# Vision tower on eight cores: the last chunk of the first embedding multiplied natively in float32, variances in three steps, and new orders of work on the engines

**Profiler page.** One profiled execution on the slowest core, in us unless ns is written; L12 is line 12 of the kernel. 1 busy time (PEld: TensorE's weight loads), 2 busy tenths in 40 slices (PEclk: granted clock), 3 DMA queues, 4 the chain that ended last, 5 costly groups with the idle time before them and its releaser, 6 DMA issues. The chain is left out here.

```text
span 122.6 us, 2138 instructions; the slowest of 8 cores (121.6 to 122.6 us)
## 1 busy us (share of the span) xinstructions
PE 108.4 (88%) x671; PEld 101.2 (83%) x671; DVE 96.6 (79%) x269; ACT 66.7 (54%) x163; POOL 45.7 (37%) x50
## 2 busy tenths in 40 slices
PE   6948879992977999999999999998998979979970
PEld 6637769991966999999999999997987968969960
DVE  0179969999981393996764898999999798999961
ACT  4024082490333055289990189858479889495310
POOL 5200021946099861233000003336392558910070
PEclk9999999999999999999999999999999999999997
DMA  2999999930003000020200000000000002110133
GB/s 62 229 279 286 320 310 335 321 129 0 0 1 50 0 0 5 1 53 1 50 0 5 0 3 0 5 0 0 0 0 0 3 0 71 65 65 3 57 130 140
DMA packets 5170, 9.13 MB, mean 74 GB/s; under 512 B 514, under 2 KB 3368, under 8 KB 5160
## 3 DMA queue, kind: packets, MB, share of 16 engines
q1 hardware_dynamic: 5160, 9.01, 24.1%
HBM read 7.40 MB, written 1.61 MB: 73 GB/s over the span
## 5 line engine op out<-in xcount | busy, mean ns | idle before, releaser
L550 POOL TENSOR_TENSOR rstd_shift<-var_epsY,minus_half 98x4 f32<-98x4 f32 x4 | 5.0, 1258 | 23.2 <-DVE var_epsY L673 23.2
L496 POOL TENSOR_TENSOR gate<-gate,h2T 128x392 f32<-128x392 f32 x5 | 6.0, 1208 | 12.4 <-DVE gate L735 12.4
L279 POOL TENSOR_TENSOR hL<-hT,hH 128x392 fp32r<-128x392 f32 x4 | 4.2, 1058 | 16.9 <-DVE hH L273 11.9
L888 PE MATMUL bank<-hT,q 128*98 128x98 f32 (+1 forms) x64 | 9.7, 297 | 0.0
L909 PE MATMUL bank<-PT,ht 98*128 98x196 f32 (+1 forms) x64 | 9.5, 301 | 0.0
L909 PEld LDWEIGHTS bank<-PT,ht 98*128 98x128 f32 x64 | 9.3, 191 | 0.0
L888 PEld LDWEIGHTS bank<-hT,q 128*98 128x98 f32 x64 | 8.3, 166 | 0.2
L273 ACT ACTIVATE ht<-bank 98x512 f32<-98x512 f32 x5 | 2.9, 589 | 9.7 <-DVE statX L652 9.7
L545 POOL TENSOR_TENSOR rstd<-var_epsX,minus_half 98x4 f32<-98x4 f32 x4 | 4.9, 1224 | 8.5 <-DVE var_epsX L673 8.4
L780 PE MATMUL bank<-pat2H,WpH 128*128 128x392 f32 x16 | 6.0, 375 | 2.2 <-DVE pat2L L279 2.2
L584 ACT ACTIVATE P<-P,neg_max 98x98 f32<-98x98 f32 (+1 forms) x16 | 6.5, 412 | 2.2 <-DVE neg_max L702 2.1
(11 more groups left out here) (182 smaller groups left out, 382.9 us busy)
## 6 DMA issues: line engine op xcount, KB each, us to landing
pix<-in_x SPq DMA_DIRECT2D x6, 392.0 KB, 9.5
first<-in_first SPq DMA_DIRECT2D x6, 328.0 KB, 6.8
out<-gate SPq DMA_DIRECT2D x8, 196.0 KB, 1.9
first<-in_x SPq DMA_DIRECT2D x3, 392.0 KB, 8.5
row_x<-stored_line_x SPq DMA_DIRECT2D x3, 150.1 KB
qk<-in_attn_qk SPq DMA_DIRECT2D x1, 256.0 KB, 11.3
ov<-in_attn_ov SPq DMA_DIRECT2D x1, 256.0 KB, 11.7
first<-in_ffn_W_r SPq DMA_DIRECT2D x1, 256.0 KB, 8.5
```

The source lines that it names most:

```text
L496: eng.tensor_tensor(o, o, h2T[a][:, c, :], ALU.add).then_inc(result_done.sem(a, c), 1)
L550: pool.tensor_tensor(inverse, var_eps["Y"][a][:], minus_half[:], ALU.pow).then_inc(rstd_y.sem(a), 1)
L888: pe.matmul(bank("S", a, i)[0:TT, query_block(h)], q[a % Q_RING][:, c, qs], hT[a][:, c, ks], start=c == 0, stop=False)
```

**Old kernel.**

- time, median of 3 runs: 125.08 us (124.86 to 125.58)
- the profiled execution's own time: 124.7 us
- its span, slowest core (all cores): 122.6 us (121.6 to 122.6)
- granted clock, all cores: 0.978 to 0.995
- TensorE busy (PE): 108.4 us, 88%
- VectorE (DVE): 96.6 us, 79%
- ScalarE (ACT): 66.7 us, 54%
- GpSimd (POOL): 45.7 us, 37%

**Reference program.**

```python
# x: (64, 3, 224, 224); 196 patches of 16x16x3 = 768 numbers for each image; DIM = 256
y = einsum('npd,ed->npe', patches, W) + b
h = y + positional_embedding(256)
# attention, on layernorm(h)
scores = einsum('bsd,de,bte->bst', n, qk, n) / 16        # causal mask, softmax
h = h + einsum('bst,btd,de->bse', softmax(scores), n, ov)
# feed-forward, on layernorm(h)
x_prev = x shifted by one token
xr = mu_r * x + (1 - mu_r) * x_prev
xk = mu_k * x + (1 - mu_k) * x_prev
out = sigmoid(xr @ W_r.T) * (square(relu(xk @ W_k.T)) @ W_v.T)
h = h + out
```

**Patch.**

- Chunk 5 of the first pair's embedding is no longer split: TensorE multiplies it in float32 as it landed (FIRST_SPLIT). The low part of the weights of chunk 5 is still made, since the later pairs use it.
- `variance`, four dependent small operations in a row (six for the second layer norm), becomes three functions, which the order of VectorE now sets apart with other work between them.
- The table of engines, the orders of all four engines and the PSUM banks are new. The number of operations is otherwise unchanged. Among the moves: GpSimd has two low parts of patches (it had five) and none of the splits of weights 0 and 3; VectorE takes these; the first pair's two embeddings are both copied out by ScalarE, ahead of the patches of pair 1; the low part of the last patches of pair 2 goes from VectorE to GpSimd.

```diff
-FIRST_SPLIT = (1, 2, 3, 4, 5)
+FIRST_SPLIT = (1, 2, 3, 4)
...
-    "x2_normal": "vvaaaavvaaaaaaaa", "first_high": "-vvaav", "first_low": "-vvvvv", "wp_high": "vaavva", "wp_low": "gvvvvv",
-    "pat_high": "vaaaaaaaa", "pat_low": "vvvggvggg", "embed_T": "vaavvava", "ht_done": "vavaaava", "q_done": "vaaaaaaa",
+    "x2_normal": "vvaaaaaaaavvaavv", "first_high": "-avaa-", "first_low": "-vvvv-", "wp_high": "vvvvva", "wp_low": "vgvvvv",
+    "pat_high": "vavaaaaav", "pat_low": "vvvvggvvv", "embed_T": "aavavvaa", "ht_done": "aaaavvaa", "q_done": "aavavava",
...
         @block.gpsimd
-            wp_low_part(pool, 0); hidden_low(pool, 0, 1); patches_low(pool, 2, 0); patches_low(pool, 2, 1); rstd_of_x(0)
-            patches_low(pool, 3, 0); rstd_of_x(1); weight_low_part(pool, 0); patches_low(pool, 3, 1); weight_low_part(pool, 3)
-            patches_low(pool, 3, 2); hidden_low(pool, 1, 0); rstd_of_x(2); hidden_low(pool, 2, 0); rstd_of_x(3)
+            wp_low_part(pool, 1); patches_low(pool, 2, 1); patches_low(pool, 2, 2); ov_low_part(pool); rstd_of_x(0)
+            rstd_of_x(1); rstd_of_x(2); hidden_low(pool, 2, 0); hidden_low(pool, 2, 1); rstd_of_x(3); hidden_low(pool, 3, 0)
...
         @block.scalar
-            wp_high_part(act, 1); wp_high_part(act, 2); first_high_part(act, 3); first_high_part(act, 4); wp_high_part(act, 5)
-            patches_high(act, 1, 1); embedding(act, 0, 1); patches_high(act, 1, 2); hidden_high(act, 0, 0)
+            first_high_part(act, 1); first_high_part(act, 3); first_high_part(act, 4); wp_high_part(act, 5)
+            embedding(act, 0, 0); embedding(act, 0, 1); patches_high(act, 1, 1); hidden_high(act, 0, 1)
...
         @block.vector
-            def variance(a, v, stats, parts, made):
+            def variance_gap(a, v, stats, parts):
...
+            def variance_square(a, v, parts):
+                mean_gap = mean_gaps[v][a]
                 dve.wait_ge(*parts.done(a, 0))
                 dve.scalar_tensor_tensor(mean_gap[:], mean_gap[:], 0.25, mean_gap[:], ALU.mult, ALU.mult).then_inc(parts.sem(a), 1)
...
+            def variance(a, v, parts, made):
                 dve.wait_ge(*parts.done(a, 4 if v == "Y" else 2))
...
-            patches_low(dve, 1, 1); hidden_high(dve, 0, 1); chunk_sum(dve, 0); patches_low(dve, 1, 2); hidden_low(dve, 0, 0)
-            chunk_sum(dve, 1); statistics_x(0, 0); statistics_x(0, 1); statistics_x(0, 2); statistics_x(0, 3)
-            ht_part(dve, 0, 0); variance_x(0); embedding(dve, 1, 1); centre(0); patches_low(dve, 2, 2); centre(1)
-            statistics_x(1, 0); statistics_x(1, 1); statistics_x(1, 2); statistics_x(1, 3); ht_part(dve, 1, 0); variance_x(1)
...
+            chunk_sum(dve, 1); patches_high(dve, 1, 2); statistics_x(0, 1); patches_low(dve, 1, 2); patches_low(dve, 2, 0)
+            statistics_x(0, 2); statistics_x(0, 3); centre(0); embedding(dve, 1, 0); centre(1); variance_gap_x(0)
+            statistics_x(1, 0); variance_square_x(0); statistics_x(1, 1); variance_x(0); statistics_x(1, 2)
+            statistics_x(1, 3); patches_low(dve, 3, 0); variance_gap_x(1); embedding(dve, 2, 0); patches_low(dve, 3, 1)
...
         @block.tensor
-            embed(1, 0, 0); turn_h(0, 0); embed(1, 1, 0); turn_h(0, 1); embed(1, 0, 1); embed(1, 1, 1); embed(1, 2, 1)
-            mean_columns(0); mean_columns(1); embed(1, 2, 0); embed(2, 0, 1); embed(2, 0, 0, ht_done.done(0, 0)); turn_h(1, 0)
-            turn_h(1, 1); embed(2, 1, 0); embed(2, 2, 0); row_of_x(0); embed(2, 1, 1); embed(3, 0, 0); line_of_x(1)
+            embed(1, 0, 0); turn_h(0, 0); turn_h(0, 1); embed(1, 0, 1); embed(1, 1, 0); embed(1, 1, 1); mean_columns(0)
+            embed(1, 2, 1); mean_columns(1); embed(1, 2, 0); embed(2, 0, 1); embed(2, 1, 1); turn_h(1, 0); turn_h(1, 1)
+            embed(2, 0, 0); embed(2, 1, 0); embed(2, 2, 0); row_of_x(0); embed(2, 2, 1); embed(3, 0, 0); embed(3, 1, 0)
```

More of the change, by code:

```diff
@@ L74 @@
 ENGINES = {
-    "x2_normal": "vvaaaavvaaaaaaaa", "first_high": "-vvaav", "first_low": "-vvvvv", "wp_high": "vaavva", "wp_low": "gvvvvv",
-    "pat_high": "vaaaaaaaa", "pat_low": "vvvggvggg", "embed_T": "vaavvava", "ht_done": "vavaaava", "q_done": "vaaaaaaa",
[L77 to L81, removed]
+    "x2_normal": "vvaaaaaaaavvaavv", "first_high": "-avaa-", "first_low": "-vvvv-", "wp_high": "vvvvva", "wp_low": "vgvvvv",
+    "pat_high": "vavaaaaav", "pat_low": "vvvvggvvv", "embed_T": "aavavvaa", "ht_done": "aaaavvaa", "q_done": "aavavava",
+    "p_normal": "aaavvvvvavvavvvv", "pt_done": "vvvvaavvaavvaaaa", "z_high": "avvaaaaa", "prev_r": "aaaaaaaa",
+    "prev_k": "aaaaaaaa", "relu_done": "vvvavava", "kk_done": "avaaaaaa", "result_done": "vvgggvvv", "ov_high": "a",
+    "ov_low": "g", "added": "vv", "x_row_copied": "a", "x_line_copied": "vva", "w_high": "v-vaa", "w_low": "v-vvv",
+    "h_high": "vavavvvv", "h_low": "vvvvgggv", "r_high": "vaaavaav", "r_low": "gggvggvg", "k_high": "vaaavaaa",
+    "k_low": "ggvgggvv", "kk_high": "vvaaavaa", "kk_low": "ggvvvvvv",
 }
@@ L569, in _ @@
             pool.wait_ge(power_made, 1)
-            wp_low_part(pool, 0); hidden_low(pool, 0, 1); patches_low(pool, 2, 0); patches_low(pool, 2, 1); rstd_of_x(0)
-            patches_low(pool, 3, 0); rstd_of_x(1); weight_low_part(pool, 0); patches_low(pool, 3, 1); weight_low_part(pool, 3)
-            patches_low(pool, 3, 2); hidden_low(pool, 1, 0); rstd_of_x(2); hidden_low(pool, 2, 0); rstd_of_x(3)
[L573 to L576, removed]
+            wp_low_part(pool, 1); patches_low(pool, 2, 1); patches_low(pool, 2, 2); ov_low_part(pool); rstd_of_x(0)
+            rstd_of_x(1); rstd_of_x(2); hidden_low(pool, 2, 0); hidden_low(pool, 2, 1); rstd_of_x(3); hidden_low(pool, 3, 0)
+            rstd_of_y(0); rstd_of_y(1); r_low_part(pool, 0, 0); k_low_part(pool, 0, 0); k_low_part(pool, 0, 1)
+            r_low_part(pool, 0, 1); rstd_of_y(2); kk_low_part(pool, 0, 0); k_low_part(pool, 1, 1); r_low_part(pool, 1, 0)
+            kk_low_part(pool, 0, 1); rstd_of_y(3); k_low_part(pool, 2, 0); k_low_part(pool, 2, 1); r_low_part(pool, 2, 0)
+            r_low_part(pool, 2, 1); result(pool, 1, 0); result(pool, 1, 1); r_low_part(pool, 3, 1); result(pool, 2, 0)
         @block.scalar
@@ L595, in _ @@
             act.activation(first_exp[:], first_exp[:], ACT.Exp)
-            wp_high_part(act, 1); wp_high_part(act, 2); first_high_part(act, 3); first_high_part(act, 4); wp_high_part(act, 5)
-            patches_high(act, 1, 1); embedding(act, 0, 1); patches_high(act, 1, 2); hidden_high(act, 0, 0)
-            patches_high(act, 2, 0); patches_high(act, 2, 1); ht_part(act, 0, 1); patches_high(act, 2, 2)
-            embedding(act, 1, 0); halve(act); weight_high_part(act, 4); patches_high(act, 3, 0); ht_part(act, 1, 1)
@@ L600, in _ @@
[L600 to L623, removed]
@@ L624, in _ @@
-            kk_high_part(act, 3, 0); tanh(3, 0); tanh(3, 1)
+            first_high_part(act, 1); first_high_part(act, 3); first_high_part(act, 4); wp_high_part(act, 5)
+            embedding(act, 0, 0); embedding(act, 0, 1); patches_high(act, 1, 1); hidden_high(act, 0, 1)
+            patches_high(act, 2, 0); ht_part(act, 0, 0); patches_high(act, 2, 1); ht_part(act, 0, 1); weight_high_part(act, 3)
+            embedding(act, 1, 1); patches_high(act, 2, 2); halve(act); weight_high_part(act, 4); ov_high_part(act)
@@ new lines, in _ @@
+            patches_high(act, 3, 0); ht_part(act, 1, 0); patches_high(act, 3, 1); ht_part(act, 1, 1); row_of_x_copy(act, 0)
+            embedding(act, 3, 0); q_part(act, 0, 0); hidden_high(act, 1, 1); q_part(act, 0, 1); embedding(act, 3, 1)
+            exponential(0, 0); exponential(0, 1); normal(act, 0, 0); exponential(0, 2); exponential(0, 3); normal(act, 0, 1)
+            q_part(act, 1, 1); normal(act, 0, 2); ht_part(act, 3, 0); ht_part(act, 3, 1); exponential(1, 0); exponential(1, 1)
+            exponential(1, 2); exponential(1, 3); q_part(act, 2, 1); line_of_x_copy(act, 3); pt_part(act, 1, 0)
@@ new lines, in _ @@
+            pt_part(act, 1, 1); exponential(2, 0); exponential(2, 1); exponential(2, 2); normal(act, 2, 0)
+            z_high_part(act, 0, 0); exponential(2, 3); normal(act, 2, 3); z_high_part(act, 1, 1); q_part(act, 3, 1)
+            exponential(3, 0); exponential(3, 1); exponential(3, 2); exponential(3, 3); pt_part(act, 2, 0); pt_part(act, 2, 1)
+            pt_part(act, 3, 0); pt_part(act, 3, 1); x2_tokens(act, 0, 2); x2_tokens(act, 0, 3); pt_part(act, 3, 2)
+            pt_part(act, 3, 3); z_high_part(act, 2, 0); z_high_part(act, 2, 1); previous_r(act, 0, 0); previous_k(act, 0, 0)
@@ new lines, in _ @@
+            previous_r(act, 0, 1); x2_tokens(act, 1, 0); previous_k(act, 0, 1); x2_tokens(act, 1, 1); x2_tokens(act, 1, 2)
+            k_high_part(act, 0, 1); x2_tokens(act, 1, 3); r_high_part(act, 0, 1); z_high_part(act, 3, 0)
+            z_high_part(act, 3, 1); previous_k(act, 1, 0); previous_k(act, 1, 1); previous_r(act, 1, 0); previous_r(act, 1, 1)
```

(120 more changed lines are left out.)

32 lines of the change are left out of this document (removed), and 26 rows, old and new, of the table BANKS.

**Forecast.** TensorE, busy 88% of the span, was taken as the bound, its idle time as the possible gain. An early -3.2 us, with 0.9 us lost again after 80 us, left -2.3 us: 122.8 us, range 120.8 to 125.2 us.

**Outcome.** Change in run time: -5.0%.

The kernel after takes 118.86 us (median of 4 runs, 118.69 to 119.25) against 125.03 us before: ratio 0.950, 95% interval 0.947 to 0.954.

What follows compares the result with a forecast made beforehand.

Steps and rivals of the forecast that it cites:

- VectorE sets the pace after 80 us, so 0.9 us of the lead is lost again.: After 80 us: VectorE, busy 37.68 of 42.60 us, cannot follow wholly, so 0.9 us of the gain is lost.
- The early term: Before 80 us, called the first third: native chunk, first transposes, 2.17 us wait and other idle time, summed to -3.2 us.
- the 1.6 us of idle time from 16 to 42 us: TensorE's other idle time before 42 us; half was counted as gained, 0.8 us.
- its two named waits: TensorE before 42 us: 0.65 us for the first transposes, mostly to go; 2.17 us for pair 2's last patches, wholly.
- the 2.17 us wait for the last patches of pair 2: TensorE before 42 us, waiting for their low part; with GpSimd making it, the whole 2.17 us was to go.
- The native chunk: First embedding, chunk 5 in float32: about 0.6 us longer on TensorE, about 0.9 us spared on VectorE.
- The other side: VectorE delivers embeddings and splits late, TensorE waits from 42 us on, time ends at 126 us; slower given 0.13.

**Why the prediction was wrong: the direction held, the gain was 6.2 us instead of 2.3.**

**Main cause.** TensorE does the same work in both kernels, and the time fell by what it no longer waits. About two thirds lie before 42 us: its idle time from 16 to 42 us fell from 4.43 to 0.15 us. A kernel with the new orders up to the last embedding and the old ones behind it took 120.78 us against 124.9 us, 4.1 us of the 6.2 us. The other 2 us come with the new late orders, where the waits after 80 us fell from 2.7 to 1.2 us; which of the late moves did it is shown only for the variances (below).

**The step that failed: "VectorE sets the pace after 80 us, so 0.9 us of the lead is lost again."** It was argued from VectorE being busy for 37.68 of 42.60 us there. The kernel with only the early half new shows it false: its six waits after 80 us are those of the kernel before, each within 0.02 us, and come about 4 us earlier. Nothing of the lead was lost. Of these waits only 1.4 us are for VectorE, so being busy for 88% of a stretch it still set little of TensorE's pace. As the trace reads, VectorE could move forward with TensorE because it brought no backlog: it was idle for 8.4 of the 38 us from 42 to 80 us. In addition the new late orders gained about 2 us, which the sum did not have. So what it put after 80 us had the wrong sign: forecast +0.9 us, measured about -2 us, and that is 2.9 of the 3.9 us by which the forecast was off.

**The early term was too small: forecast -3.2 us, measured -4.1 us.** Only half of the 1.6 us of idle time from 16 to 42 us that lay outside its two named waits was counted, and nearly all of it went. Its main entry, the 2.17 us wait for the last patches of pair 2, did vanish with GpSimd making them (1.88 us there, beside 2.61 us before on VectorE), as predicted. But that wait was not the cause by itself. With that one operation moved ahead of the centring in the kernel before, the wait went, and TensorE waited 2.98 us for the inverse deviation of pair 1 instead of 2.17 and 0.78 us; the time was 125.3 us. As the traces read, the gain needed two more changes of order. `line_of_x(1)`, the call that uses this inverse deviation, comes later on TensorE: the inverse deviation itself is not sooner (36.66 us, before 35.17 us), but TensorE reaches the call at 36.72 us and doesn't wait. This was not run by itself. And the low parts of pair 3 were taken from GpSimd: with those and two weights back on GpSimd TensorE waited 0.48 and 2.77 us for them, and full-clock cores (granted clock 0.995 or more) took 119.5 us instead of 116.1 us. Of that, the 2.77 us are less GpSimd's speed than its list, where the part stood behind an inverse deviation that GpSimd waited 2.20 us for; GpSimd with a better order was not tried.

**The native chunk cost nothing, where it had been said to cost time by itself.** It was priced at 0.6 us more on TensorE, from chunk 0, which took 1.79 us at the start, against 0.9 us less on VectorE. Chunk 5 took 1.48 us, and the next product began 1.01 to 1.58 us behind its start, beside 1.1 us for three passes. Alone it gave 124.81 us, ratio to the kernel before 0.9994 (0.9970 to 1.0017).

**The variances were not priced at all, and their place matters.** In one piece at the place of their last step they made the kernel after 122.78 us instead of 118.86 us, in one piece at the first place 120.43 us. As the traces read, what this costs is not the few tenths of a microsecond of small operations: in both forms TensorE waits 1.5 to 1.7 us for a low part that GpSimd makes, which takes about 2.9 us beside a row of VectorE operations and 1.67 us in the kernel after. With that part given to VectorE the wait went on all eight cores, yet the time stayed at 120.28 us, with mean granted clocks of 0.955 to 0.985 on 37 of 40 cores; on the three at full clock, 116.4 us, the loss was gone. So part of the late gain, about 1.6 us, rests on the order in which two engines happen to reach shared data. The traces show it, the time only on those three cores.

**The other side**, that VectorE would deliver late and the time end at 126 us, did not come: from 42 to 80 us TensorE is busy for 38.00 of 38.00 us in both kernels.
